# First MLP products in three passes of split operands, with the split of h2T on ScalarE and VectorE

## The chip, the cores and the metric

One core of a Trainium2 chip runs the whole program. Its engines work from queues of their own, in order: TensorE (PE in the profile; PEld is its weight load), VectorE (DVE), ScalarE (ACT), GpSimd (POOL) and SyncE (SP, which issues DMAs here). They meet at semaphores. The metric is the device time of one execution in microseconds (us).

## The reference

The input is x of shape (8, 512, 128): 8 sequences of 512 tokens with 128 channels.

```python
x = x + 0.5 * ffn(layernorm(x))     # two layers of local attention and a gated MLP
x = x + attn(layernorm(x))          # linear attention and an MLP
x = x + 0.5 * ffn(layernorm(x))

def layer(x, wqkv, qs, ksc, wo, lg, lb, w1, b1, w2, b2):    # in ffn, DEPTH = 2 times
    h = shift_token(x)                   # second half of the channels from the token before
    q, k, v = heads(split(h @ wqkv, 3))  # 8 heads of 64
    q, k = rotary(l2norm(q) * qs, l2norm(k) * ksc)
    x = x + local_attention(q, k, v) @ wo     # windows of 64, own and previous one
    h = shift_token(x)
    h = (h - mean(h)) / sqrt(var(h) + 1e-5) * lg + lb
    a, g = split(h @ w1 + b1, 2)         # 128 -> 2 * 341
    return x + (a * gelu(g)) @ w2 + b2
```

The change touches the product `h @ w1` in `layer` (341 columns for a, 341 for g).

## The kernel before

All sequences stay in SBUF. A unit is one sequence in one layer, so a sweep of `ffn` has 16 units (UNITS) and there are two sweeps (f = 0, 1), with the linear attention between them. `pipeline` runs 18 bodies in a sweep: body i does the attention of unit i (flag U0), the last tiles and the output projection of unit i - 1 (U1), and the MLP of unit i - 2 (U2). Bodies 0, 1, 15, 16 and 17 are written out; 2 to 14 are a hardware loop. From body 16 on U0 is off; in body 17 U2 alone is on. Each body has four steps s = 0..3, one for each tile of 128 tokens. Each engine has its own `body` in which its work for one step stands in a fixed order; nothing else sets the order.

PE in one step: products of k and q (`product`, three passes of split operands in f32r each: hi x hi, hi x lo, lo x hi), transposes of rot (`turn`), the product of v, mask and scores (L749, L758; the mask is added by a product with the identity), transposes of the probabilities (L705), the output projection `wo` into bank bM (L798), probabilities times V (L823).

The MLP of unit i - 2 lies among these. Step 0: DVE's statistics of h2, and POOL's rstd and shift. Step 1: ACT normalises (`hn`, L945), PE transposes hn into bank bV (L811), ACT copies that to SBUF (`h2T`, L951), and `hidden` (L679) makes two of six products with w1: chunk 0 of g into bV, chunk 1 of g into bM. Bank bM holds the result of `wo` until DVE has added it to Y (L1098, semaphore x1_done). Step 2: ACT's GELU of a chunk of g (L887) frees a bank, `hidden` puts the chunk of a into it, DVE gates the two (L1010, yT), and so on for three chunks: products 4, 2, 3 and 5. Step 3: the product with w2.

ACT's order in step 1: squares of k and q, copies of kT, qT and V, `hn`, the first half of the exponentials (L908), the copy of h2T, the logarithm and exponential that give the inverse norms (`roots`), the second half of the exponentials, the load of the GELU table, GELU, the copy of oT, GELU. DVE's: rotation of k (`turned(1)`), sums of squares, row maxima (L1068), two copies of pT (L1053), rotation of q (`turned(0)`, L1026 and L1029), x1 (L1098), the inverse norms (L1044 to L1048), reciprocals of the sums. POOL then multiplies rot by the inverse norms (L1240), which PE's next `turn` wants.

`w1` is a tile of its own, copied by a DMA of SP from `w1all` (both layers, scaled by lng) in each body. The mask of the scores lies in SBUF four times side by side.

Of the kernel before, what the change touches and what calls it, by code (L numbers as in the profile page):

```python
# [47 lines left out]
ZEROS, SETS = 8, 3 + 7 * DEPTH  # L48
EARLY_SETS = 3 + 6
# [17 lines left out]
def constants():  # L67
# [21 lines left out]
    mask = np.zeros((P, 2, 2, P), f)  # L89
    mask[:, :, :, :] = np.where(seen, 0.0, MASKED)[:, None, None, :]  # L90
    mask[:, 1, :, :] += np.where(c < WINDOW, MASKED, 0.0)[:, None, :]
# [26 lines left out]
def build(nc, t, out):  # L118
    with ExitStack() as ctx:  # L119
# [21 lines left out]
        w1 = sb("w1", [P, 2 * HID])  # L141
        w2 = sb("w2", [P, DEPTH, 3, D])
        ropeL = sb("ropeL", [P, DEPTH, TILES, 2, 2, DH])
        mask = sb("mask", [P, 2, 4 * P], BF16)
# [38 lines left out]
        h2T = sb("h2T", [P, N])  # L183
# [19 lines left out]
        mask32 = tables[:, 4 * TILES * DH:].rearrange("p (a n) -> p a n", a=2)  # L203
# [15 lines left out]
        n1T = h2T  # L219
# [30 lines left out]
        w1_in, w1_ready, g_done, yT_done = sem("w1_in"), sem("w1_ready"), sem("g_done"), sem("yT_done")  # L250
# [21 lines left out]
        def pipeline(eng, body, after={}):  # L272
# [7 lines left out]
            with eng.Fori(2, UNITS - 1) as i:  # L280
                body(i, True, True, True)
# [89 lines left out]
        def middle_pe(pe):  # L371
# [54 lines left out]
            def mlp(k, par, cur, nxt, prev):  # L426
                if cur:
                    pe.wait_ge(en2T, k + 1)
                    for c in range(AFC):
                        wait(pe, egelu, AFC * (k - 1) + c + 1)  # L430
                        nc.tensor.matmul(ps[:, 1 + c, :], wa1[:, c * P:(c + 1) * P], n1T[:, :], start=True, stop=True).then_inc(pw1, 1)
# [19 lines left out]
        def middle_act(act):  # L451
            def rows_out(ready, count, done):

                act.wait_ge(ready, count)
                nc.scalar.activation(n1T[:, :], ps[:, 0, :], ACT.Identity, bias=ab[:, :], scale=ag[:, :]).then_inc(done, 1)
# [141 lines left out]
        def _(sp):  # L597
            def body(f, i, U0, U1, U2):
                g0 = TILES * (UNITS * f + i)
                for s in range(TILES):  # L600
# [16 lines left out]
                    if s == 3 and U1:  # L617

                        wait(sp, w1_ready, 6 * (UNITS * f + i - 1))
                        layer = (i - 1) // SEQS  # L620
                        sp.dma_start(w1[:, :], w1all[:, bass.ds(layer, 1), :]).then_inc(w1_in, 16)

# [12 lines left out]
            load(tables, t["tables"], tables_in)  # L635
# [30 lines left out]
        def _(pe):  # L666
            def body(f, i, U0, U1, U2):
# [7 lines left out]
                def hidden(bank, c):  # L675
# [3 lines left out]
                    nc.tensor.matmul(bank[0:rows, :], w1[:, h * HID + off:h * HID + off + rows], h2T[:, :],  # L679
                                     start=True, stop=True).then_inc(w1_ready, 1)  # L680

                for s in range(TILES):
# [58 lines left out]
                    if qs:  # L741
# [85 lines left out]
                    if s == 1 and U2:  # L827
                        pe.wait_ge(h2T_evac, unit - 1)
                        pe.wait_ge(w1_in, 16 * (unit - 1))
                        hidden(bV, 0)  # L830
# [4 lines left out]
                        hidden(bM, 1)  # L835
                    if s == 2 and U2:
# [26 lines left out]

            pe.wait_ge(first_in, 16 * FIRST)
            pe.wait_ge(zeros_set, ZEROS)
            pe.wait_ge(w_lo, 1)
            for f in range(2):
                state_in(f, 0)
                pipeline(pe, lambda i, *parts: body(f, i, *parts), {0: after_first, 1: after_second} if f == 0 else {})
# [5 lines left out]
        def _(act):  # L875
            def body(f, i, U0, U1, U2):
# [13 lines left out]
                for s in range(TILES):  # L890
# [75 lines left out]
                    if s == 1 and U2:  # L966
                        gelu(0, bV, 1)
# [21 lines left out]
            for f in range(2):  # L989
                state_rows(f, 0)  # L990
                pipeline(act, lambda i, *parts: body(f, i, *parts), {0: after_first} if f == 0 else {})
# [5 lines left out]
        def _(dve):  # L997
            def body(f, i, U0, U1, U2):
# [15 lines left out]
                for s in range(TILES):  # L1014
# [188 lines left out]
            for half in range(2):  # L1203
# [132 lines left out]
```

## Time and profile before

| | |
|---|---|
| median of 3 runs | 1632.49 us (1631.92 to 1640.05) |
| the profiled execution: time, span from first to last instruction | 1633.45 us, 1631.7 us |
| granted TensorE clock, mean over the span | 0.954 |
| busy: PE, PEld | 1424.7 us (87%), 1101.0 us (67%) |
| busy: DVE, ACT, POOL | 1150.1 us (70%), 1140.0 us (70%), 952.5 us (58%) |

The profile is of one execution. A row of a timeline has the start, the time and the engine, the line of the kernel, the operation and its tiles (out<-in), how many instructions are merged in it (x4), and in brackets how long the engine had been idle and what ended that. One F32 product is two records of PE. The ends of PE's records are modelled, and records of neighbours overlap.

### The profile page before, as it was taken

To read this page: it belongs to the slowest core of one execution; us is meant where nothing else is said; L and a number is where in the kernel's file an instruction comes from. 1 tells how busy PE (TensorE), PEld (TensorE's weight loads), DVE (VectorE), ACT (ScalarE), POOL (GpSimd) and SP (SyncE) were. 2 spreads that over 40 slices of the span, in tenths; PEclk is the share of its full clock that TensorE was granted. 3 is DMA by queue.
4 is the path that set the end of the run, shared out by engine and by line. 5 is a ranking of instruction groups with operands and counts; after the bars stand their busy time and mean duration, and the time that the engine had idled before them with its cause. 6 is when DMAs were issued, how large, how long until landed. Compare 5 with 4: busy or idle time off the path is not lost. (4 is left out here: it accounts for less than half of the span.)

```text
span 1631.7 us, 43575 instructions
## 1 busy us (share of the span) xinstructions
PE 1424.7 (87%) x15128; PEld 1101.0 (67%) x15128; DVE 1150.1 (70%) x2380; ACT 1140.0 (70%) x3509; POOL 952.5 (58%) x838
## 2 busy tenths in 40 slices
PE   4669999999999999945869478999999999999984
PEld 2557777777777777734847357777777777777762
DVE  6997777777777777635745698777777777777752
ACT  2558888888888888832225267888888888888872
POOL 3456777777777777710000156777777777777761
PEclk8799999999999999977979789999999999999998
DMA  5111111111111111100000111111111111111111
GB/s 206 24 42 26 45 45 47 47 46 46 45 45 45 44 44 41 36 15 1 0 1 1 23 30 46 45 44 44 44 44 44 44 44 44 44 44 44 38 30 67
DMA packets 94277, 67.46 MB, mean 41 GB/s; under 512 B 73232, under 2 KB 73360, under 8 KB 94096
## 3 DMA queue, kind: packets, MB, share of 16 engines
q1 hardware_dynamic: 94224, 66.76, 15.8%
q8 instruction: 32, 0.52, 0.1%
q14 instruction: 21, 0.17, 0.0%
HBM read 7.34 MB, written 2.10 MB: 6 GB/s over the span
## 5 line engine op out<-in xcount | busy, mean ns | idle before, releaser
L1231 POOL TENSOR_TENSOR rot<-t,rot 128x512 f32<-128x512 f32 x256 | 327.3, 1279 | 189.4 <-DVE rot L1029 189.4
L1240 POOL TENSOR_TENSOR rot<-rot,rn 128x1024 f32<-128x1024 f32 x128 | 244.4, 1909 | 290.5 <-DVE rn L1048 283.8
L908 ACT ACTIVATE pr<-ps,nmax 128x128 f32<-128x128 f32 x1024 | 360.6, 377 | 67.6 <-DVE nmax L1068 67.6
L1258 POOL TENSOR_TENSOR pr<-pr,rs 128x512 f32<-128x512 f32 x256 | 261.1, 1041 | 86.7 <-DVE rs L1104 86.7
L1026 DVE TENSOR_TENSOR t<-ps,ropeL 128x512 f32<-128x512 f32 x256 | 175.2, 685 | 81.1 <-ACT sq L915 71.1
L691 PE MATMUL ps<-wqkv_hi,hT_hi 128*128 (+1 forms) x384 | 201.3, 524 | 30.2 <-DVE rot L1029 15.4
L908 ACT ACTIVATION_READ_ACCUMULATOR pr<-ps,nmax 128x1 f32 x1024 | 222.2, 217 | 0.0
L679 PE MATMUL ps<-h2T,w 128*128 128x512 f32 (+1 forms) x384 | 205.0, 631 | 16.5 <-ACT h2T L951 6.5
L1068 DVE TENSOR_REDUCE nmax<-ps 128x8 f32<-128x1024 f32 x128 | 156.3, 1221 | 42.4 <-PE ps L758 38.7
L823 PE MATMUL ps<-pT,Vm 128*64 128x64 f32 x2048 | 137.0, 232 | 44.7 <-DVE pT L1053 40.9
L1029 DVE TENSOR_TENSOR rot<-ps,ropeL 128x512 f32<-128x512 f32 x256 | 174.0, 680 | 0.0
L1010 DVE SCALAR_TENSOR_TENSOR yT<-ps,cols,gS 128x512 f32<-128x512 f32 (+1 forms) x96 | 71.6, 746 | 132.5 <-PE ps L679 130.1
L691 PE MATMUL ps<-wqkv_hi,hT_lo 128*128 (+1 forms) x384 | 157.2, 409 | 0.0
L691 PE MATMUL ps<-wqkv_lo,hT_hi 128*128 (+1 forms) x384 | 156.6, 408 | 0.0
L823 PEld LDWEIGHTS ps<-pT,Vm 128*64 128x64 f32 x2048 | 111.4, 140 | 64.4 <-issue 57.3
L1062 DVE TENSOR_REDUCE ss<-sq 128x16 f32<-128x1024 f32 x128 | 154.7, 1209 | 0.0
L698 PEld LDWEIGHTS ps<-ids,rot 128*128 128x128 f32 x1024 | 122.1, 145 | 40.4 <-POOL rot L1240 14.3
L698 PE MATMUL ps<-ids,rot 128*128 128x128 f32 x1024 | 143.7, 280 | 6.4 <-POOL rot L1240 4.8
L758 PE MATMUL ps<-kT,qT 64*64 64x128 f32 x4096 | 138.3, 273 | 8.0 <-ACT qT L923 7.7
L705 PE MATMUL ps<-ids,pr 128*128 128x128 f32 x1024 | 144.7, 279 | 0.0
L798 PE MATMUL ps<-wo,oT 128*128 (+1 forms) x1024 | 136.4, 276 | 3.1 <-DVE hT_lo L1111 3.1
L705 PEld LDWEIGHTS ps<-ids,pr 128*128 128x128 f32 x1024 | 111.7, 141 | 38.6 <-issue 33.8
(150 smaller groups left out, 2870.0 us busy)
## 6 DMA issues: line engine op xcount, KB each, us to landing
Vm<-Vs SPq DMA_DIRECT2D x224, 128.0 KB, 2.4
w<-w1all SPq DMA_DIRECT2D x32, 341.0 KB, 2.6
yst<-Y SPq DMA_DIRECT2D x32, 128.0 KB
h<-Y SPq DMA_DIRECT2D x32, 128.0 KB
yst<-Y SPq DMA_DIRECT2D x32, 112.0 KB
h<-Y SPq DMA_DIRECT2D x32, 112.0 KB
out<-X SPq DMA_DIRECT2D x8, 256.0 KB, 2.0
Y<-in_wqkv SPq DMA_DIRECT2D x2, 768.0 KB, 8.1
```

Source lines behind the costliest of these rows:

```text
L679: nc.tensor.matmul(bank[0:rows, :], w1[:, h * HID + off:h * HID + off + rows], h2T[:, :], start=True, stop=True).then_inc(w1_ready, 1)
L691: mm = nc.tensor.matmul((bQ, bK, bV)[n], h[:, s * P:(s + 1) * P], w[:, layer, n * INNER:(n + 1) * INNER].rearrange("p a n -> p (a n)"), st ...
L698: mm = nc.tensor.transpose(bT[n][:, c * P:(c + 1) * P], rot[:, ts, n, c * P:(c + 1) * P], eye[:, :])
L705: mm = nc.tensor.transpose(bT[b][:, n * P:(n + 1) * P], pr[:, tp % 2, 4 * b + n, :], eye[:, :])
L823: mm = nc.tensor.matmul(bT[0][head, pair * P + w * WINDOW:pair * P + (w + 1) * WINDOW], (Vs if w else Vm)[:, tp, pair * P + h * DH:pair * ...
L908: e = nc.scalar.activation(pr[:, ts % 2, b, :], bS[h][:, pair * P:(pair + 1) * P], ACT.Exp, bias=nmax[:, 4 * h + pair:4 * h + pair + 1], a ...
L1026: nc.vector.tensor_tensor(t1[:, n, :, :], bank.rearrange("p (h d) -> p h d", h=HEADS), cosines.unsqueeze(1).to_broadcast([P, HEADS, DH]), ...
L1029: nc.vector.tensor_tensor(rot[:, s, n, :].rearrange("p (h c d) -> p h c d", h=HEADS, c=2), bank.rearrange("p (h c d) -> p h c d", h=HEADS, ...
L1068: nc.vector.tensor_reduce(nmax[:, :], bS2, AX.X, ALU.max, negate=True).then_inc(nmax_ready, 1)
L1231: nc.gpsimd.tensor_tensor(rot[:, s, n, :], t1[:, n, :, :].rearrange("p h d -> p (h d)"), rot[:, s, n, :], ALU.add).then_inc(added[n], 1)
L1240: nc.gpsimd.tensor_tensor(both, both, rn[:, tn // 2, (tn % 2) * 2 * HEADS:(tn % 2 + 1) * 2 * HEADS] .unsqueeze(2).to_broadcast([P, 2 * HEA ...
L1258: nc.gpsimd.tensor_tensor(p4, p4, rs[:, 4 * b:4 * b + 4].unsqueeze(2).to_broadcast([P, 4, P]), ALU.mult).then_inc(pn_done, 1)
```

## The change

The six products with w1 become three passes each, with w1 and h2T split into a high part (rounded to f32r) and the rest. ACT's copy out of bV now makes h2T_hi and stands ahead of the exponentials. DVE then subtracts it from bV to make h2T_lo, between its copies of pT and its rotation of q in step 1. In step 1 the product in bM comes first, then that in bV; the GELUs keep their order and count accordingly. The split of w1 is made on ACT and POOL once for each layer and sweep, ahead of bodies 2 and 10, so the loop is cut in two there; SP's copies of w1 go. PE waits for the split where it first uses it in step 1. In the linear attention n1T moves from h2T to oT. The mask is kept once and read with a repeated row.

```diff
@@ pipeline
-            with eng.Fori(2, UNITS - 1) as i:
+            with eng.Fori(2, SEQS + 2) as i:
+                body(i, True, True, True)
+            after.get(SEQS + 1, nothing)()
+            with eng.Fori(SEQS + 2, UNITS - 1) as i:
                 body(i, True, True, True)
@@ SP, step 3
-                    if s == 3 and U1:
-
-                        wait(sp, w1_ready, 6 * (UNITS * f + i - 1))
-                        layer = (i - 1) // SEQS
-                        sp.dma_start(w1[:, :], w1all[:, bass.ds(layer, 1), :]).then_inc(w1_in, 16)
@@ PE, hidden
-                    nc.tensor.matmul(bank[0:rows, :], w1[:, h * HID + off:h * HID + off + rows], h2T[:, :],
-                                     start=True, stop=True).then_inc(w1_ready, 1)
+                    cut = slice(h * HID + off, h * HID + off + rows)
+                    nc.tensor.matmul(bank[0:rows, :], w1_hi[:, cut], h2T_hi[:, :], start=True, stop=False)
+                    nc.tensor.matmul(bank[0:rows, :], w1_lo[:, cut], h2T_hi[:, :], start=False, stop=False)
+                    nc.tensor.matmul(bank[0:rows, :], w1_hi[:, cut], h2T_lo[:, :], start=False, stop=True).then_inc(w1_ready, 1)
@@ PE, masks
-                                nc.tensor.matmul(bS[h][toks, :], eyeb[head, head], mask[head, 1 if s == 2 and w == 0 else 0, :],
+                                nc.tensor.matmul(bS[h][toks, :], eyeb[head, head], mask[head, 1 if s == 2 and w == 0 else 0, :].unsqueeze(1).to_broadcast([DH, PAIRS, P]),
@@ PE, step 1
-                        pe.wait_ge(h2T_evac, unit - 1)
-                        pe.wait_ge(w1_in, 16 * (unit - 1))
-                        hidden(bV, 0)
+                        pe.wait_ge(w1_hi_set, w1_set[0])
+                        pe.wait_ge(w1_lo_set, w1_set[0])
+                        pe.wait_ge(h2T_done, unit - 1)
                         if U1:
                             pe.wait_ge(x1_done, gP)
                         else:
                             pe.wait_ge(x1_done, g0 - TILES)
                         hidden(bM, 1)
+                        hidden(bV, 0)
@@ ACT, step 1
+                    if s == 1 and U2:
+                        act.wait_ge(h2T_ready, unit - 1)
+                        nc.scalar.copy(h2T_hi[:, :], bV).then_inc(h2T_evac, 1)
                     if qs:
                         exponentials(0)
-                    if s == 1 and U2:
-                        act.wait_ge(h2T_ready, unit - 1)
-                        nc.scalar.copy(h2T[:, :], bV).then_inc(h2T_evac, 1)
...
-                        gelu(1, bM, 2)
+                        gelu(1, bM, 1)
...
-                        gelu(0, bV, 1)
+                        gelu(0, bV, 2)
@@ ACT, ahead of bodies 2 and 10
+            def mlp_weights(f, layer):
+                if f == 0 and layer == 0:
+                    act.wait_ge(tables_set, SETS)
+                wait(act, w1_ready, 6 * (UNITS * f + SEQS * layer))
+                nc.scalar.copy(w1_hi[:, :], w1all[:, layer, :]).then_inc(w1_hi_set, 1)
@@ DVE, step 1, between the copies of pT and the rotation of q
+                    if s == 1 and U2:
+                        dve.wait_ge(h2T_evac, unit - 1)
+                        nc.vector.tensor_tensor(h2T_lo[:, :], bV, h2T_hi[:, :].bitcast(F32), ALU.subtract).then_inc(h2T_done, 1)
@@ DVE, start
-            for half in range(2):
-                nc.vector.tensor_copy(mask[:, :, half * 2 * P:(half + 1) * 2 * P], mask32).then_inc(tables_set, 1)
+            nc.vector.tensor_copy(mask[:, :, :], mask32).then_inc(tables_set, 1)
@@ POOL, ahead of bodies 2 and 10
+            def mlp_weights(f, layer):
+                pool.wait_ge(w1_hi_set, DEPTH * f + layer + 1)
+                nc.gpsimd.tensor_tensor(w1_lo[:, :], w1all[:, layer, :], w1_hi[:, :].bitcast(F32), ALU.subtract).then_inc(w1_lo_set, 1)
```

## Rows read from the trace of the kernel before

**Rows 1.** Busy time by stretch, one body: length, busy (x instructions), PEclk, DMA.
```profile
333.60:374.05 40.45, 39.25 (x450) 30.39 (x449) 30.05 (x58) 33.69 (x107) 29.51 (x26) 1.00 0.18 44
```
**Rows 2.** Timeline of ACT, the normalising activations of two neighbouring bodies.
```profile
371.70 1.76 ACT L945 ACTIVATE hn<-h,shift,rstd 128x128 f32<-128x128 f32 x4
...
412.15 1.75 ACT L945 ACTIVATE hn<-h,shift,rstd 128x128 f32<-128x128 f32 x4
```
**Rows 3.** Timeline of PE, end of step 1 and start of step 2.
```profile
374.44 0.60 PE L811 MATMUL ps<-ids,hn 128*128 128x128 f32 x4
...
377.06 1.98 PE L679 MATMUL ps<-h2T,w 128*128 128x512 f32 x4 [0.21 <-ACT h2T L951]
...
380.26 0.62 PE L698 MATMUL ps<-ids,rot 128*128 128x128 f32 x4
380.77 1.13 PE L679 MATMUL ps<-h2T,w 128*128 128x512 f32 x2
```
**Rows 4.** Timeline of DVE in the same body, steps 1 and 2.
```profile
374.84 1.27 DVE L1053 COPY pT<-ps 128x512 f32<-128x512 f32 x2
376.04 0.68 DVE L1026 TENSOR_TENSOR t<-ps,ropeL 128x512 f32<-128x512 f32 x1
...
377.23 0.27 DVE L1098 TENSOR_TENSOR Y<-ps,Y 128x128 f32 x1
...
382.23 0.75 DVE L1010 SCALAR_TENSOR_TENSOR yT<-ps,cols,gS 128x512 f32<-128x512 f32 x1 [3.28 <-PE ps L679]
```
**Rows 5.** Timeline of ACT in the same body, steps 1 and 2.
```profile
374.95 0.37 ACT L908 ACTIVATE pr<-ps,nmax 128x128 f32<-128x128 f32 x1 [1.50 <-DVE nmax L1068]
...
376.33 0.60 ACT L951 COPY h2T<-ps 128x512 f32<-128x512 f32 x1
...
380.02 0.69 ACT L887 ACTIVATE gS<-ps,cols 128x512 f32<-128x512 f32 x1
```
**Rows 6.** Timeline of POOL in the same body.
```profile
378.27 1.90 POOL L1240 TENSOR_TENSOR rot<-rot,rn 128x1024 f32<-128x1024 f32 x1 [4.52 <-DVE rn L1048]
```
**Rows 7.** Timeline of PE, one product of three passes (q in step 1).
```profile
368.50 0.49 PE L691 MATMUL ps<-wqkv_hi,hT_hi 128*128 x1
368.83 0.39 PE L691 MATMUL ps<-wqkv_lo,hT_hi 128*128 x1
369.06 0.39 PE L691 MATMUL ps<-wqkv_hi,hT_lo 128*128 x1
```
**Rows 8.** Timeline of PE in step 2, MLP products, mask and neighbours.
```profile
383.04 1.09 PE L679 MATMUL ps<-h2T,w 128*85 128x512 f32 x2
384.06 0.41 PE L749 MATMUL ps<-mask,eyeb 64*64 64x512 bf16 x4
...
385.76 1.02 PE L679 MATMUL ps<-h2T,w 128*128 128x512 f32 x2
386.62 0.60 PE L705 MATMUL ps<-ids,pr 128*128 128x128 f32 x4
...
389.13 1.09 PE L679 MATMUL ps<-h2T,w 128*85 128x512 f32 x2
```
**Rows 9.** One line's instructions, hT_lo: count, ns min/median/max, first and last start, forms.
```profile
L1111 DVE TENSOR_TENSOR hT_lo<-ps,hT_hi x32: 680/680/692, 16.3 to 1523.7; 128x512 fp32r<-128x512 f32 x32
```
**Rows 10.** One line's instructions, weight loads of the split products.
```profile
L691 PEld LDWEIGHTS ps<-wqkv_lo,hT_hi x384: 187/190/338, 17.3 to 1560.0; 128*128 128x128 f32 x192
```
**Rows 11.** Timeline of PE, body 17 of the second sweep.
```profile
1612.05 3.78 PE L679 MATMUL ps<-h2T,w 128*128 128x512 f32 x4 [0.68 <-ACT h2T L951]
```
**Rows 12.** Timeline of all engines, body 16 of the second sweep, step 1.
```profile
1579.91 0.37 ACT L908 ACTIVATE pr<-ps,nmax 128x128 f32<-128x128 f32 x1 [1.05 <-DVE nmax L1068]
...
1580.32 0.60 PE L811 MATMUL ps<-ids,hn 128*128 128x128 f32 x4
```
**Rows 13.** Timelines of DVE and POOL at the start.
```profile
16.35 0.69 DVE L1111 TENSOR_TENSOR hT_lo<-ps,hT_hi 128x512 fp32r<-128x512 f32 x1 [1.30 <-ACT hT_hi L972]
...
58.09 3.41 POOL L1278 TENSOR_TENSOR wqkv_lo<-Y,wqkv_hi 128x1536 fp32r<-128x1536 f32 x1
```

More of the change, by code:

```diff
@@ L47 @@
 FIRST, TABLES, HIDDEN, LATE = 2, 2, 2, 3
-ZEROS, SETS = 8, 3 + 7 * DEPTH
-EARLY_SETS = 3 + 6
+ZEROS, SETS = 8, 2 + 7 * DEPTH
+EARLY_SETS = 2 + 6
 AH, ADH, AF = 16, 8, 512
@@ L88, in constants @@
     seen = (a <= c) & (c <= a + WINDOW)
-    mask = np.zeros((P, 2, 2, P), f)
-    mask[:, :, :, :] = np.where(seen, 0.0, MASKED)[:, None, None, :]
-    mask[:, 1, :, :] += np.where(c < WINDOW, MASKED, 0.0)[:, None, :]
+    mask = np.zeros((P, 2, P), f)
+    mask[:, :, :] = np.where(seen, 0.0, MASKED)[:, None, :]
+    mask[:, 1, :] += np.where(c < WINDOW, MASKED, 0.0)
     hm = np.arange(P) // ADH
@@ L140, in build @@
         w1all = sb("w1all", [P, DEPTH, 2 * HID])
-        w1 = sb("w1", [P, 2 * HID])
+        w1_hi = sb("w1_hi", [P, 2 * HID], F32R)
+        w1_lo = sb("w1_lo", [P, 2 * HID], F32R)
         w2 = sb("w2", [P, DEPTH, 3, D])
         ropeL = sb("ropeL", [P, DEPTH, TILES, 2, 2, DH])
-        mask = sb("mask", [P, 2, 4 * P], BF16)
+        mask = sb("mask", [P, 2, P], BF16)
         cols = sb("cols", [P, COLUMNS])
@@ L182, in build @@
         hn = sb("hn", [P, TILES, D])
-        h2T = sb("h2T", [P, N])
+        h2T_hi = sb("h2T_hi", [P, N], F32R)
+        h2T_lo = sb("h2T_lo", [P, N], F32R)
         ff = sb("ff", [P, N])
@@ L218, in build @@
         nA = sq[:, N:2 * N].rearrange("p (t d) -> p t d", t=TILES)
-        n1T = h2T
+        n1T = oT[:, :, :].rearrange("p c n -> p (c n)")
         qkA = t1[:, :, :, :].rearrange("p a h d -> p (a h d)").rearrange("p (t c) -> p t c", t=TILES)
@@ L430, in mlp @@
                         wait(pe, egelu, AFC * (k - 1) + c + 1)
-                        nc.tensor.matmul(ps[:, 1 + c, :], wa1[:, c * P:(c + 1) * P], n1T[:, :], start=True, stop=True).then_inc(pw1, 1)
+                        nc.tensor.matmul(ps[:, 1 + c, :], wa1[:, c * P:(c + 1) * P], n1T, start=True, stop=True).then_inc(pw1, 1)
                 if nxt:
@@ L454, in rows_out @@
                 act.wait_ge(ready, count)
-                nc.scalar.activation(n1T[:, :], ps[:, 0, :], ACT.Identity, bias=ab[:, :], scale=ag[:, :]).then_inc(done, 1)
+                nc.scalar.activation(n1T, ps[:, 0, :], ACT.Identity, bias=ab[:, :], scale=ag[:, :]).then_inc(done, 1)
             def attention(j, cur, nxt, prev):
@@ L634, in _ @@
             load(wqkv_in[:, 0, :], t["wqkv"][:, 0, :], first_in)
-            load(tables, t["tables"], tables_in)
+            load(tables[:, 0:4 * TILES * DH + 2 * P], t["tables"], tables_in)
             load(vecs[:, :], t["vecs"].partition_broadcast(P), tables_in)
@@ L862, in after_second, with next_w1 @@
                 pe.wait_ge(w_lo, DEPTH)
+            w1_set = [0]
+            def next_w1():
+                w1_set[0] += 1
             pe.wait_ge(first_in, 16 * FIRST)
@@ L868, in _, with second @@
                 state_in(f, 0)
-                pipeline(pe, lambda i, *parts: body(f, i, *parts), {0: after_first, 1: after_second} if f == 0 else {})
+                def second():
+                    if f == 0:
+                        after_second()
+                    next_w1()
+                pipeline(pe, lambda i, *parts: body(f, i, *parts),
+                         {**({0: after_first} if f == 0 else {}), 1: second, SEQS + 1: next_w1})
                 if f == 0:
@@ L990, in _ @@
                 state_rows(f, 0)
-                pipeline(act, lambda i, *parts: body(f, i, *parts), {0: after_first} if f == 0 else {})
+                pipeline(act, lambda i, *parts: body(f, i, *parts),
+                         {**({0: after_first} if f == 0 else {}), 1: lambda: mlp_weights(f, 0), SEQS + 1: lambda: mlp_weights(f, 1)})
                 if f == 0:
@@ L1287, in _ @@
             pool.wait_ge(zeros_set, ZEROS)
+            def mlp_weights(f, layer):
+                pool.wait_ge(w1_hi_set, DEPTH * f + layer + 1)
+                nc.gpsimd.tensor_tensor(w1_lo[:, :], w1all[:, layer, :], w1_hi[:, :].bitcast(F32), ALU.subtract).then_inc(w1_lo_set, 1)
             for f in range(2):
-                pipeline(pool, lambda i, *parts: body(f, i, *parts), {0: after_first} if f == 0 else {})
+                pipeline(pool, lambda i, *parts: body(f, i, *parts),
+                         {**({0: after_first} if f == 0 else {}), 1: lambda: mlp_weights(f, 0), SEQS + 1: lambda: mlp_weights(f, 1)})
 _INPUTS = {
```

5 lines of the change are left out of this document (3 added, 2 removed).

## Prediction

> **What bounds the kernel now.** I read the busy times by stretch first, to find one regular body of the loop, then the timelines of all engines through that body, looking at each place where the matrix engine (PE) starts late. One body takes 40.45 us: the first normalising activation of two neighbouring bodies stands that far apart [rows 2]. PE is busy in 39.25 of these, ACT in 33.69, DVE in 30.05, POOL in 29.51 [rows 1]. That looks like a kernel in which every PE nanosecond counts. The reader should see in rows 3 to 6 that it isn't quite so in step 1, the only step in which PE stands still for long: the products of the MLP begin at 377.06 after 0.21 us of idle time, ended by ACT's copy of h2T (376.33 + 0.60 = 376.93, so 0.13 us from that end to the product) [rows 3, 5]. Over the same time DVE works without a break: two copies of pT from 374.84, the rotations from 376.04, the addition that makes x1 at 377.23 to 377.50 [rows 4], then three small operations that end the inverse norms, for which POOL has waited 4.52 us; POOL's multiplication ends at 380.17 and PE's transposes of rot start at 380.26 [rows 3, 6]. So in step 1 PE, DVE and POOL run nearly neck and neck, and what decides there is which of them the change makes later.
>
> **Part 1, the products themselves.** An F32 product is two records of PE, and in a stream with no wait it holds PE for 0.86 us (385.76 to the next start at 386.62); alone, from start to end, 1.09 (383.04, 389.13) [rows 8]. Three passes of split operands exist already, for q, k and v: starts 0.33 and 0.23 us apart, the last 0.39 long, so 0.95 alone and 3 x 0.23 = 0.69 in a stream [rows 7]. The price of a product falls by 0.17 in a stream and by 0.14 alone. If nothing else moved, six products in each body would give back about 1 us.
>
> A third pass brings a third weight load. A load takes 0.19 us [rows 10], less than the 0.23 between two starts [rows 7], and weight loads are busy in 30.39 of 40.45 us [rows 1]: I count them at nothing. The Trainium skill (Perfetto Trace Analysis, Identifying the Most-Contended Engine) holds the other reading: matmul busy time is a poor measure, and TensorE's room is judged by how busy its weight loads are. By that rule this change loads PE more, not less; the trace agrees with it only so far that busy time overstates PE here. What it would give stands below as a rival.
>
> **Part 2, the new step on DVE and the order of the first two products.** ACT's copy (now h2T_hi) stands ahead of the first exponentials. It can start when PE's transposes end, 374.44 + 0.60 = 375.04 [rows 3], so about 375.1, where the exponentials started at 374.95 [rows 5]. They start some 0.6 later (375.1 plus 0.5 of ACT's queue), but the copy no longer lies between the two halves and its 0.5 is given back: the second half, the table load and the first GELU come 0.1 to 0.2 later. Queued behind this wait on ACT are all of these; the first GELU ends at 380.71 before [rows 5], 380.9 after, and PE comes to the product that wants it only at about 381.5, so that costs nothing.
>
> h2T_hi is there at 375.7, before DVE has finished the pT copies (374.84 + 1.27 = 376.11) [rows 4], so DVE doesn't wait. The subtraction of 128x512 out of PSUM is the operation that makes hT_lo: 0.68 us [rows 9], of which 0.60 shows in the pitch of DVE's queue (two copies take it from 374.84 to 376.04) [rows 4]. It stands ahead of the rotations, so these, x1 and the inverse norms each come 0.60 later: x1 ends at 378.10.
>
> Here lies the point. Before, the first product of the pair was that of bank bV, which needs h2T alone, and its 0.86 us covered the wait for x1, which bank bM must have. Now the product in bM goes first. It can't start before 378.10 + 0.13 = 378.23, though h2T_lo was ready at 376.7. PE idles some 1.3 us. Six passes then end at 378.23 + 0.33 + 4 x 0.23 + 0.39 = 379.87; before, the pair ended at 377.06 + 1.98 = 379.04 [rows 3]. Step 2 begins **0.83 us later**. What is late next: POOL's multiplication ends 0.60 later, at 380.77, but PE wants it at 380.26 + 0.83 = 381.09, so POOL has become free of blame by 0.3.
>
> **Part 3, step 2.** The four other products give time back. The first of them ended 1.02 after the transposes before it (380.88 to 381.90) [rows 3], part of it waiting for the GELU that ended at 380.71; that wait is gone, and a stream's 0.69 stands for it: -0.33. The second waits for DVE's gating operation (382.23 + 0.75 = 382.98, product at 383.04) [rows 4, 8]; that operation follows the product before, so it moves with it, and the product's own length falls from 1.09 to 0.95: -0.14. The third -0.17, the fourth, alone after the small products, -0.14. Sum for a body: +0.83 - 0.33 - 0.14 - 0.17 - 0.14 = **+0.05 us**. ACT's and DVE's operations behind these products wait for the products, so they follow. Steps 3 and 0 have no such product and I see no wait there that changes. There are 14 full bodies in each of two sweeps: 28 x 0.05 = +1.4.
>
> **Part 4, the ends of the sweeps.** In body 16 there are no rotations to wait for, but the exponentials would now wait for the transposes: from 1579.91 to 1580.32 + 0.60 + 0.5 + 0.1 = 1581.5, with 0.5 given back, so the GELU comes 1.1 later; the four products that follow return 0.6 to 0.7. +0.4 each, +0.8 for two [rows 12]. In body 17 all is one chain: the pair took 3.78 us there, twice its usual time, and GELU began after both products [rows 11]. Now h2T_lo adds 0.72, the three passes (0.95, less than twice as long there: about 1.65) end at 1614.4 instead of 1615.8, and GELU starts then. PE must still stream the other product, so the next starts some 1.2 earlier, and four shorter products add 0.1 each. I take -1.5 (between -0.5 and -2), -3 for two.
>
> **Part 5, the rest.** The w1 split runs four times: a subtraction of 682 columns on POOL is 682/1536 of the 3.41 us of the wqkv split, 1.5 us, and a copy on ACT before it [rows 13]. POOL stood idle 4.52 us in step 1 [rows 6], which covers most of it; without that cover 1.5 each. I take +0.4 in all, between 0 and 6. SyncE loses 32 copies of w1 and their waits; no idle time of an engine that I found was ended by them: 0. The mask is read with a repeated row instead of four copies: the same 512 columns, 0 taken; the records of the four concurrent products last 0.41 us [rows 8], and if a repeated read ran at half the rate, 0.2 for each of 128 groups would cost 26 us. Less mask at the start shortens DVE's work ahead of hT_lo, where DVE already waits 1.30 us for ACT [rows 13]: 0. The loop split in two has the same bodies and one jump fewer: 0; where a jump falls may move a body by 0.1 to 0.3 us either way.
>
> **The sum.** +1.4 + 0.8 - 3 + 0.4 = -0.4 us. The profiled execution took 1633.45 (its span of 1631.7 and 1.75 around it), 0.96 above the median 1632.49. So 1633.05 for it, and 1632.1 for the median; I say **1632**. About 0.5% (8.2 us) is what a measurement of this kernel can tell from no change.
>
> **Rivals.**
> *A, the likeliest (58%): the wait for x1 eats the gain.* A body changes by -0.2 to +0.25 us, by the doubts on the wait's length and on DVE's pitch: 1626 to 1639.
> *B, faster (20%): the wait for x1 is shorter than I think*, because the DVE chain of step 1 comes earlier once ACT's order changes. For it: PE is busy 97% of a body [rows 1]. Against it: DVE is shown working without a break up to x1 [rows 4]. With no wait at all, POOL bounds next: its +0.60 instead of +0.83 gives -0.18 a body, 1627; with POOL also out of the way, -1.0 a body: 1632 - 31 = 1601.
> *C, slower (15%): step 2 doesn't give back.* If the GELU and gating chain there, not PE, set the times, the +0.83 stays. For it: PE waits in step 2 for both. Against it: both start from products that get shorter. At full price 28 x 0.8 = 22 us: 1654; it decides from 0.3 us a body on, when less than two thirds return.
> *D, slower (5%): the mask read with a repeated row is slow:* 1632 + 26 = 1658.
> *E, slower (2%): weight loads bound PE*, so 0.19 for each of six added loads comes to the path: 28 x 1.14 = 32 us: 1664. The rows speak against it (0.19 under 0.23).
> Faster by more than 0.5%: B less the 2% in which POOL holds it at 1627, 18%. Slower: C, D and E, 22%, less 2% in which C stays under its point: 20%. The rest, 62%, is no change that can be told. The range reaches into B and C until about 2 in 10 are left out: 1615 to 1650.
>
> **What would show it.** In a body's timeline after: PE idle about 1.3 us before the MLP products of step 1, ended by DVE's addition to Y; x1 0.6 later against pT's copies; three passes 0.23 apart; the body still 40.4 to 40.6 us. If PE doesn't idle there, B is right; if the products of step 2 begin 0.8 later and still end 0.5 later or more, C; if the mask products' records grow past 0.41, D; if starts of the passes are more than 0.3 apart, E. The prediction is wrong above all if x1 isn't what the first product waits for.

## The result, and the profile after

The changed kernel takes **1646.28 us** (median of 21 runs, 1636.64 to 1654.18) against 1634.42 (21 runs, 1631.92 to 1642.59) for the kernel before on the same chips. The ratio is 1.0058, with a 95% interval of 1.0041 to 1.0074: slower by 0.6%, where no change was forecast. The profiled execution has a span of 1645.2 us against 1631.7, so 13.5 us are to be explained.

The first view is the timeline of one regular body after the change, the counterpart of [rows 2 to 6, 8]. Its normalising activations start at 377.09, so 5.39 us are to be taken off to compare a time with the body shown before. Lines of PE, then DVE, ACT and POOL:

```profile
381.95 0.29 PE L825 MATMUL ps<-pT,Vs 128*64 128x64 f32 x4
383.63 0.47 PE L680 MATMUL ps<-h2T_hi,w_hi 128*128 128x512 f32 x1 [1.40 <-DVE Y L1123]
383.94 0.40 PE L681 MATMUL ps<-h2T_hi,w_lo 128*128 128x512 f32 x1
384.18 0.40 PE L682 MATMUL ps<-h2T_lo,w_hi 128*128 128x512 f32 x1
...
387.41 0.40 PE L682 MATMUL ps<-h2T_lo,w_hi 128*128 128x512 f32 x1
...
389.62 0.41 PE L751 MATMUL ps<-mask,eyeb 64*64 64x512 bf16 x4
...
381.42 0.68 DVE L1099 TENSOR_TENSOR h2T_lo<-ps,h2T_hi 128x512 fp32r<-128x512 f32 x1
...
383.21 0.28 DVE L1123 TENSOR_TENSOR Y<-ps,Y 128x128 f32 x1
...
387.95 0.75 DVE L1031 SCALAR_TENSOR_TENSOR yT<-ps,cols,gS 128x512 f32<-128x512 f32 x1 [3.49 <-PE ps L682]
...
380.46 0.59 ACT L962 CAST h2T_hi<-ps 128x512 fp32r<-128x512 f32 x1 [1.61 <-PE ps L813]
...
384.26 1.91 POOL L1264 TENSOR_TENSOR rot<-rot,rn 128x1024 f32<-128x1024 f32 x1 [5.13 <-DVE rn L1069]
```

PE stands still for 1.40 us before the pair, and DVE's addition to Y (383.21 + 0.28 = 383.49) ends the stall 0.14 later. The passes start 0.23 apart, and the mask products' records are 0.41 long as before. All this was foretold. Now the same kernel by windows: three stretches of one body (335.30 to 377.09), then the whole of the next. Columns: length, busy us (x instructions) of PE, weight loads, DVE, ACT, POOL, then PEclk, DMA share, GB/s.

```profile
335.30:341.70 6.40, 4.53 (x84) 4.01 (x83) 6.37 (x10) 4.75 (x21) 2.05 (x2) 1.00 0.19 41
341.70:345.10 3.40, 3.25 (x8) 2.60 (x9) 0.69 (x5) 3.37 (x9) 2.62 (x2) 0.50 0.00 0
345.10:377.09 31.99, 31.65 (x368) 26.02 (x370) 23.59 (x46) 25.85 (x81) 24.87 (x24) 1.00 0.17 37
377.09:417.41 40.32, 37.95 (x458) 31.52 (x461) 30.64 (x59) 33.63 (x108) 29.52 (x27) 1.00 0.17 36
```

The two bodies issue the same work, yet the first takes 41.79 us and the second 40.32. In the first there is a stretch of 3.4 us, from the end of the stall on, with a granted clock of 0.50, the lower of the two levels, 1.2 GHz in place of 2.4. PE's timeline there shows what it does to the pair:

```profile
341.85 0.77 PE L680 MATMUL ps<-h2T_hi,w_hi 128*128 128x512 f32 x1 [1.40 <-DVE Y L1123]
342.42 0.63 PE L681 MATMUL ps<-h2T_hi,w_lo 128*128 128x512 f32 x1
342.84 0.63 PE L682 MATMUL ps<-h2T_lo,w_hi 128*128 128x512 f32 x1
...
345.26 0.40 PE L693 MATMUL ps<-wqkv_hi,hT_lo 128*128 x1
```

The stall before it is the same 1.40, but passes start 0.42 apart instead of 0.23. The clock is at 0.50 from 341.70 on, and the pair's first pass starts only at 341.85: here it fell while PE stood still. The lengths of all bodies, from the starts of the normalising activations (an asterisk where the body holds such a stretch):

```
body    2      3      4      5      6      7      8      9      10     11     12     13     14     15     16
sweep 1 41.41* 41.95* 40.36  41.86* 40.32  41.79* 40.32  40.30  41.89* 39.92  41.79* 40.24  41.80* 37.63  39.55*
sweep 2 41.86* 40.34  40.33  41.87* 40.33  41.89* 40.31  40.32  41.90* 39.94  40.26  40.27  40.26  37.62  34.37*
```

Of the 28 full bodies 11 have one, and each costs about 1.55 us (41.87 against 40.33): **17 us**. The stall itself is in all of them, 1.40 us long in 23 and 1.80 in five, of which three have a stretch at 0.50. In the eleven the clock falls between 0.2 us before the end of the stall and 0.45 after it, in one 1.45 after. Before, no full body showed a clock under 1.00; they took 40.45 in sweep 1 and 40.77 in sweep 2. Body 16 grew from 36.38 to 39.55 and from 31.27 to 34.37. PE's timeline there, one line of before and then two of after:

```profile
700.44 1.12 PE L679 MATMUL ps<-h2T,w 128*128 128x512 f32 x2 [1.42 <-ACT gS L887]
```
```profile
710.17 0.69 PE L680 MATMUL ps<-h2T_hi,w_hi 128*128 128x512 f32 x1 [2.16 <-ACT gS L900]
710.66 0.63 PE L681 MATMUL ps<-h2T_hi,w_lo 128*128 128x512 f32 x1
```

PE's wait for the GELU grew from 1.42 to 2.16, and the products behind it ran at 0.50.

The span then adds up. Bodies 2 to 15: +9.4 in sweep 1 and +0.7 in sweep 2, which is 17 of clock less some 7 by which the undisturbed bodies became shorter. Body 16: +3.2 and +3.1. Body 17: -2.4, and -1.1 up to the end in sweep 2. Start and middle: -0.7 and +1.4. Together +13.5.

### The profile page after: what moved, and what is told of

The parts are those of the page before. It is cut to its first block and busy times, and to the rows that moved or that the text cites. A ratio compares the mean times of both kernels' runs of the same rounds, so it can differ in the third digit from the quotient of the medians.

```text
span 1645.2 us, 43436 instructions
## 1 busy us (share of the span) xinstructions
PE 1404.0 (85%) x15320; PEld 1151.4 (70%) x15320; DVE 1168.2 (71%) x2411; ACT 1144.1 (70%) x3513; POOL 959.1 (58%) x842
## 5 line engine op out<-in xcount | busy, mean ns | idle before, releaser
L693 PE MATMUL ps<-wqkv_hi,hT_hi 128*128 (+1 forms) x384 | 182.0, 474 | 26.9 <-DVE rot L1050 15.9
L825 PE MATMUL ps<-pT,Vm 128*64 128x64 f32 x2048 | 136.3, 231 | 39.8 <-DVE pT L1074 35.9
L680 PE MATMUL ps<-h2T_hi,w_hi 128*128 128x512 f32 x192 | 93.6, 487 | 55.0 <-DVE Y L1123 42.4
L760 PEld LDWEIGHTS ps<-kT,qT 64*64 64x64 f32 x4096 | 116.2, 133 | 25.2 <-issue 18.6
```

The lines of the kernel that those rows point to most:

```text
L693: mm = nc.tensor.matmul((bQ, bK, bV)[n], h[:, s * P:(s + 1) * P], w[:, layer, n * INNER:(n + 1) * INNER].rearrange("p a n -> p (a n)"), st ...
L760: mm = nc.tensor.matmul(bS[h][toks, pair * P:(pair + 1) * P], qT[head, pair, toks], kT[head, pair, ts * P + w * WINDOW:ts * P + w * WINDOW ...
L825: mm = nc.tensor.matmul(bT[0][head, pair * P + w * WINDOW:pair * P + (w + 1) * WINDOW], (Vs if w else Vm)[:, tp, pair * P + h * DH:pair * ...
```

## The experiments

Theory I: the stall before the pair is what lets the clock fall, so whatever takes PE's idle time away, moved work or filling, ends the short stretches at 0.50. Rival P: the passes themselves, or their weight loads, bring the clock down. Two further theories were about the undisturbed bodies, which were shorter than those of before although PE stalls in them: J, the cut of the loop moves them; W, the 32 copies of w1 cost time before. Clocks and bodies below are those of the profiled execution.

**1. The product in bV first again.** It needs no x1, and covers the wait for it.

```diff
+                        hidden(bV, 0)
                         if U1:
                             pe.wait_ge(x1_done, gP)
                         else:
                             pe.wait_ge(x1_done, g0 - TILES)
                         hidden(bM, 1)
-                        hidden(bV, 0)
@@ ACT
-                        gelu(1, bM, 1)
+                        gelu(1, bM, 2)
...
-                        gelu(0, bV, 2)
+                        gelu(0, bV, 1)
```

> The changed kernel with the first two products in the old order: the one in bank bV, which needs only the split h2T, ahead of the wait for x1, then the one in bM. Theory I (idle): the stall of 1.4 us that PE has before these products in the changed kernel is what lets the granted clock fall to 0.50 for 3.4 us in 11 of 28 full bodies, 1.55 us each; here the stall is under 0.5 us, no full body shows 0.50, all take 40.1 to 40.4 us, and the time is 1620 to 1628 us, below the kernel before. Theory P (passes): the clock falls because three f32r passes load PE less than the F32 product did, wherever they stand; then bodies of 41.8 us stay, about as many as in the changed kernel, and the time is 1636 to 1648.

Measured: 1632.66 us, ratio 0.9982 (0.9968 to 0.9995). Full bodies take 40.1 us (39.8 to 40.0 in the second loop), none with a clock under 1.00. PE's timeline in one of them, then windows of body 17 of sweep 1 and of the last stretch of the program:

```profile
374.73 0.47 PE L680 MATMUL ps<-h2T_hi,w_hi 128*128 128x512 f32 x1
...
376.04 0.50 PE L680 MATMUL ps<-h2T_hi,w_hi 128*128 128x512 f32 x1 [0.37 <-DVE Y L1123]
...
378.71 0.66 PE L700 MATMUL ps<-ids,rot 128*128 128x128 f32 x4 [0.30 <-POOL rot L1264]
```
```profile
726.14:773.18 47.04, 27.06 (x113) 21.00 (x114) 23.61 (x83) 10.34 (x17) 2.44 (x2) 0.62 0.00 1
1602.61:1630.20 27.59, 15.56 (x46) 10.80 (x46) 5.43 (x8) 7.33 (x11) 2.44 (x2) 0.50 0.12 45
```

The stall shrank to 0.37 and the drops went with it. But the time missed the 1620 to 1628 that was expected, because the gain was lost at the ends of the sweeps: body 17, 42.17 after the change, takes 47.04 here, and the last stretch 27.59 instead of 22.09, most of it at 0.50. There GELU waits for both products again [rows 11]. POOL is the next to be waited for (0.30).

**2. One F32 product each, everything else as after.** The products take the whole F32 operands; the low parts are made and waited for, but not used.

```diff
-                    nc.tensor.matmul(bank[0:rows, :], w1_hi[:, cut], h2T_hi[:, :], start=True, stop=False)
-                    nc.tensor.matmul(bank[0:rows, :], w1_lo[:, cut], h2T_hi[:, :], start=False, stop=False)
-                    nc.tensor.matmul(bank[0:rows, :], w1_hi[:, cut], h2T_lo[:, :], start=False, stop=True).then_inc(w1_ready, 1)
+                    nc.tensor.matmul(bank[0:rows, :], w1_hi[:, cut], h2T_hi[:, :], start=True, stop=True).then_inc(w1_ready, 1)
```

> The changed kernel, but each MLP product is one F32 product again (operands kept in F32; the subtractions are still made, at the same places, and their results not used). Order, waits and DVE's added subtraction as in the changed kernel. Theory I: the stall of 1.4 us is there, so some bodies show a granted clock of 0.50 in step 1 although no f32r pass is in the MLP; a body without it takes about 41.4 us (40.45, plus 1.17 that the pair ends later, less 0.15 for a GELU no longer waited for), so 1665 to 1685 in all. Theory P: no full body shows 0.50, and the time is about 1660 (28 x 1.0 more than before).

Measured: 1667.02 us, ratio 1.0192 (1.0162 to 1.0222). Undisturbed bodies take 41.3 us (40.9 in part of the second loop); 5 of the 28 take 42.9 to 43.05. PE's timeline in one of these five (the four records are the pair, which takes 1.98 at full clock [rows 3]), then windows of its 0.50 stretch and of the whole next body:

```profile
301.67 3.50 PE L680 MATMUL ps<-h2T_hi,w_hi 128*128 128x512 f32 x4 [1.40 <-DVE Y L1121]
```
```profile
301.95:305.35 3.40, 3.40 (x5) 1.33 (x4) 0.33 (x2) 2.89 (x6) 3.05 (x2) 0.50 0.00 0
...
338.10:379.42 41.32, 38.91 (x452) 30.47 (x455) 30.66 (x59) 33.78 (x108) 29.48 (x27) 1.00 0.16 35
```

The same stall of 1.40 and the same fall of the clock, with no split pass in the pair: rival P falls. And 41.3 against 40.33 is what the passes are worth in a body: 1.0 us, the "about 1 us" of Part 1.

**3. The addition that makes x1 moved up on DVE,** to right behind the subtraction that makes h2T_lo, ahead of the rotations.

```diff
                         nc.vector.tensor_tensor(h2T_lo[:, :], bV, h2T_hi[:, :].bitcast(F32), ALU.subtract).then_inc(h2T_done, 1)
+                    if s == 1 and U1:
+                        dve.wait_ge(wo_ready, gP)
+                        nc.vector.tensor_tensor(yt(i - 1, s), bM[:, 0:D], yt(i - 1, s), ALU.add).then_inc(x1_done, 1)
...
-                    if U1:
+                    if U1 and s != 1:
```

> The changed kernel with one move on DVE: in step 1 the addition that makes x1 stands right behind the subtraction of h2T, ahead of the rotation of q, so PE's first product, still that in bM, is released 1.2 us earlier. Theory I: PE's stall before the pair is 0.2 to 0.5 us, no full body shows a clock of 0.50, bodies take 40.1 to 40.4 us, bounded by POOL's multiplication of rot, and the time is 1620 to 1628. Theory P: drops in some ten bodies stay, 1636 to 1648.

Measured: 1624.13 us, ratio 0.993 (0.9907 to 0.9952). No full body has a clock under 1.00; they take 40.1 us. PE's timeline:

```profile
376.26 0.48 PE L680 MATMUL ps<-h2T_hi,w_hi 128*128 128x512 f32 x1 [0.20 <-DVE Y L1102]
...
380.05 0.66 PE L700 MATMUL ps<-ids,rot 128*128 128x128 f32 x4 [0.76 <-POOL rot L1267]
```

The stall is down from 1.40 to 0.20 and the drops are gone, but a body shortens by only 0.2: PE comes 1.2 earlier to the transposes of rot and waits 0.76 there for POOL. Body 16 still has its stretch at 0.50 in sweep 1 (39.56 us), but no longer in sweep 2 (31.74).

**4. The stall filled.** Six passes more into bV, between the waits for h2T_lo and x1, overwritten by the product that follows. They add work and take no wait away.

```diff
+                        for n in range(2):
+                            for w, h, start, stop in ((w1_hi, h2T_hi, True, False), (w1_lo, h2T_hi, False, False), (w1_hi, h2T_lo, False, True)):
+                                nc.tensor.matmul(bV, w[:, HID:HID + P], h[:, :], start=start, stop=stop)
                         if U1:
                             pe.wait_ge(x1_done, gP)
...
                         hidden(bM, 1)
                         hidden(bV, 0)
```

> The changed kernel with six more f32r passes on PE (a product made twice into bank bV, and overwritten) between the wait for the split h2T and the wait for x1. Nothing else moves. Theory I: PE is no longer idle while it waits for x1, so no full body shows 0.50, though the products begin no earlier: bodies take 40.3 us, the time is 1626 to 1632. Theory P: passes of the same kind don't help, drops stay, 1636 to 1648.

Measured: 1633.48 us, ratio 0.9983 (0.9965 to 1.0001), a little above the 1626 to 1632 that was expected. PE's timeline (the first of the six, and the first pass of the pair), then windows of the stretch around the pair and of the whole body:

```profile
377.71 0.47 PE L835 MATMUL ps<-h2T_hi,w_hi 128*128 128x512 f32 x1
...
379.18 0.39 PE L680 MATMUL ps<-h2T_hi,w_hi 128*128 128x512 f32 x1
```
```profile
378.50:382.00 3.50, 3.50 (x17) 2.78 (x16) 1.14 (x6) 3.47 (x11) 2.27 (x2) 1.00 0.00 0
372.55:412.87 40.32, 39.34 (x464) 32.63 (x467) 30.65 (x59) 33.63 (x108) 29.54 (x27) 1.00 0.17 36
```

This isolates the clock. The pair starts no earlier in its body than after (6.63 against 6.54 us from the body's start), the body is 40.32 as the undisturbed ones, and not one of the 28 has a clock under 1.00. Work worth nothing made the kernel 12.8 us faster than the change alone, and its slowest run (1636.07) lies below the fastest of the changed kernel (1636.64). In the profiled executions bodies 2 to 15 of the two sweeps are 16.9 us shorter, which is the 17 of the clock; body 16 gains 3.7, and the start and the last stretch lose 5.1. With experiments 2 and 3 this shows theory I: without the idle time the clock does not fall there. The idle time is needed for the fall but does not bring it each time, as 17 of the 28 bodies after the change have the stall and a clock of 1.00. The Trainium skill (TensorE: Matmul & The Clock Gate, A second HAM failure mode: psum-queue depth-cycling) tells of a kernel whose PE idles briefly and often between groups of products, and which loses throughput to a clock that goes down and up; these traces agree, with 1.40 us of idle time in a body and 1.55 us lost in each of the 11 bodies whose clock fell.

**5. As 3, and in bodies 16 and 17 the copy of h2T between the two halves of the exponentials,** where it stood before; full bodies keep the new place.

```diff
-                    if s == 1 and U2:
+                    def h2T_out():
                         act.wait_ge(h2T_ready, unit - 1)
                         nc.scalar.copy(h2T_hi[:, :], bV).then_inc(h2T_evac, 1)
+
+                    if s == 1 and U2 and U0:
+                        h2T_out()
                     if qs:
                         exponentials(0)
+                    if s == 1 and U2 and not U0:
+                        h2T_out()
```

> The version with x1 early, and one more edit: where the body has no rotation (bodies 16 and 17), ACT's copy of h2T stands between the two halves of the exponentials, as in the kernel before. Theory I (idle): in body 16 the GELU then comes about 1 us earlier, PE's stall before the third product shrinks from 2.2 to about 1.3 us, the granted clock stays at 1.00 through that body's products, and the body takes 36.5 us instead of 39.6 in the first sweep; the time is 1 to 4 us below the version with x1 early alone. Theory P (passes): the clock still falls in body 16, nothing changes by more than 1 us.

Measured: 1617.3 us, ratio 0.9881 (0.9854 to 0.9908). That is 6.8 below experiment 3, where 1 to 4 were expected; the two profiled spans differ by 3.7. Windows of body 16 of sweep 1 here; and, from the kernel after, body 16 of sweep 1:

```profile
688.85:724.64 35.79, 16.31 (x182) 13.44 (x182) 14.68 (x40) 11.80 (x32) 7.25 (x11) 0.82 0.04 8
```
```profile
700.98:740.53 39.55, 19.02 (x182) 15.30 (x182) 14.68 (x40) 11.82 (x31) 7.26 (x11) 0.75 0.03 7
```

Experiment 3 alone left this body at 39.56, so in sweep 1 ACT's order in step 1 was its whole loss: 35.79 here, against 36.38 before. In sweep 2 body 16 had no stretch at 0.50 in experiment 3 already (31.74 after 34.37), though PE's wait for the GELU was 2.16 there too; ACT's order takes it to 30.69 (31.27 before). That wait is 0.76 here. The clock is 1.00 through its MLP products; PE's busy time falls from 19.02 to 16.31 for the same 182 matmuls.

**6. As 5, with the product in bV first,** to test what the order does once PE no longer waits for x1. The edit is that of 1 on top of 5.

> The version with x1 early and the late copy, with the product in bank bV ahead of that in bM again. If POOL's multiplication of rot, not the order of the products, bounds a full body (40.1 us in both versions run so far), the full bodies stay at 40.1 us. In body 17 GELU has to wait for both products: 1.5 to 4 us longer at the end of each sweep. 3 to 8 us above the same version with bM first. If the order decided, the full body would change by 0.3 us or more.

Measured: 1626.9 us, ratio 0.9933 (0.9905 to 0.9961). Full bodies take the same 40.1 as in 5. Windows of body 17 of sweep 1 and of the last stretch:

```profile
726.39:771.58 45.19, 24.80 (x113) 19.02 (x114) 23.60 (x83) 10.33 (x17) 2.44 (x2) 0.66 0.00 1
1598.08:1625.70 27.62, 15.56 (x46) 10.80 (x46) 5.43 (x8) 7.33 (x11) 2.44 (x2) 0.50 0.12 45
```

In 5 these two took 42.52 and 21.90. In full bodies the order of the pair no longer matters, POOL sets the time there; at the ends bM first is worth 2.7 and 5.7 us, and another 1.6 and 1.2 in body 16. In all the kernel is 9.6 us above 5, where 3 to 8 were expected. This is the gain that Part 4 foretold for body 17, but larger than its 1.5 each, as the clock is lower too: 0.66 and 0.50 here, 0.75 and 0.73 in the same two stretches of 5.

**7. The kernel before with its loop cut in two,** and nothing else of the change.

```diff
-            with eng.Fori(2, UNITS - 1) as i:
+            with eng.Fori(2, SEQS + 2) as i:
+                body(i, True, True, True)
+            with eng.Fori(SEQS + 2, UNITS - 1) as i:
                 body(i, True, True, True)
```

> The kernel before, with its loop cut in two at body 10 as in the changed kernel, and nothing else. In the kernel before, the full bodies of the second sweep take 40.77 us and those of the first 40.45; PE's first pass after the loop's jump ends 0.80 us after the products before it in the second sweep and 0.50 in the first. Theory J (jump): the difference is where the code of the jump lies, so with the loop cut the second sweep's bodies take 40.4 to 40.5 and the time falls by 3 to 5 us. Theory W: it belongs to the copies of w1 by SP, which the change removed; then 40.77 stays.

Measured: 1629.32 us, ratio 0.9946 (0.9928 to 0.9964). Bodies take 40.28 in the first loop and 40.2 in the second, in both sweeps. Two places of the kernel before moved. PE's first pass behind the loop's jump, of before in sweep 2; then, in the cut kernel, PE's product and DVE's gating operation behind it:

```profile
1120.58 0.29 PE L823 MATMUL ps<-pT,Vs 128*64 128x64 f32 x4
1121.17 0.49 PE L691 MATMUL ps<-wqkv_hi,hT_hi 128*128 x1 [0.31 <-issue]
```
```profile
337.61 1.13 PE L681 MATMUL ps<-h2T,w 128*128 128x512 f32 x2
...
338.88 0.75 DVE L1012 SCALAR_TENSOR_TENSOR yT<-ps,cols,gS 128x512 f32<-128x512 f32 x1 [3.09 <-PE ps L681]
```

This wait for issue, which ten bodies of sweep 2 have (those of 40.76 us and more), is gone when the loop is cut. And the gating operation starts 0.14 after the product's end (338.74) where it took 0.33 before (381.90 to 382.23) [rows 3, 4]. Together these are the 0.17 and 0.5 us by which the bodies shortened. Over bodies 2 to 15 of both sweeps that is 9.5 us; the span gains only 4.2, mostly because body 17 of sweep 1 took 50.09 instead of 44.55, much of it at a clock of 0.50. The medians differ by 8.3 (1637.62 for the kernel before on this chip, where its runs reach from 1630.64 to 1643.28). So J is right and W is not: this kernel still makes the 32 copies. Why a cut loop issues sooner no run shows.

**8. As 5, and the inverse norms early:** ACT's roots ahead of the copy of h2T, and DVE's three small operations between x1 and the rotations, so that POOL can start sooner.

```diff
+                    if s == 1 and U0:
+                        roots(0)
                     if s == 1 and U2 and U0:
                         h2T_out()
...
-                    if s == 1 and U0:
-                        roots(0)
@@ DVE, behind the addition for x1
+                    if s == 1 and U0:
+                        inverse_norms()
@@ DVE, further down
-                    if s == 1 and U0:
-                        inverse_norms()
```

> The version with x1 early and the late copy, with the inverse norms of step 1 made earlier: ACT's logarithm and exponential ahead of the copy of h2T, where ACT waits 1.6 us, and DVE's three small operations ahead of the rotation of q. In the version with x1 early PE waits 0.76 us for POOL's multiplication of rot. If that multiplication is what bounds a full body, PE's wait for it goes, the body falls from 40.1 to 39.4 to 39.8 us, and the time is 1604 to 1616. If something else stands right behind it (the GELU ahead of the third product), the body falls by less than 0.2.

Measured: **1600.98 us, ratio 0.9779 (0.9754 to 0.9803)**, the best of all, faster than both kernels and below the 1604 to 1616 that was expected. The list of PE's waits (us in total, times, longest), of experiment 3 and then of this one, and windows of one body of each loop of this one:

```profile
PE ps L700 <- POOL rot L1267: 25.7, 34, 1.6
```
```profile
PE ps L680 <- DVE Y L1107: 8.8, 30, 1.0
...
PE ps L700 <- POOL rot L1272: 0.9, 2, 0.4
```
```profile
365.07:404.59 39.52, 38.36 (x458) 31.58 (x461) 30.64 (x59) 33.69 (x108) 29.51 (x27) 1.00 0.17 36
602.45:641.91 39.46, 38.27 (x458) 31.57 (x461) 30.58 (x59) 33.67 (x108) 29.52 (x27) 1.00 0.14 31
```

The wait for POOL is gone, and a body takes 39.5 us.

**9. The F32 kernel before with the loop cut and the early inverse norms,** to see whether 8 needs the split at all. On top of 7, ACT's roots go ahead of its first exponentials and DVE's inverse norms behind the copies of pT:

```diff
@@ ACT
+                    if s == 1 and U0:
+                        roots(0)
                     if qs:
                         exponentials(0)
...
-                    if s == 1 and U0:
-                        roots(0)
@@ DVE
                             pT_copy(1)
+                    if s == 1 and U0:
+                        inverse_norms()
...
-                    if s == 1 and U0:
-                        inverse_norms()
```

> The kernel before (F32 products, no split) with the loop cut in two and the inverse norms of step 1 made early, on ACT ahead of the exponentials and on DVE ahead of the rotation of q. It tells what the three passes are worth once nothing waits for x1 or rot. If the split gives what its passes save on PE (about 1 us a body), full bodies here take 40.1 to 40.4 us against 39.5 in the split version with the same moves, and the time is 1624 to 1630. If the early norms alone gave that version its gain, bodies take 39.5 to 39.7 us here too, and the time is about 1603.

Measured: 1626.05 us, ratio 0.9942 (0.9916 to 0.9968). Windows of one body of the first loop and of two neighbours in the second:

```profile
369.07:409.45 40.38, 39.16 (x452) 30.39 (x455) 30.14 (x58) 33.80 (x108) 29.52 (x27) 1.00 0.18 44
1330.77:1370.99 40.22, 39.04 (x452) 30.39 (x455) 30.07 (x58) 33.80 (x108) 29.50 (x27) 1.00 0.19 46
1370.99:1410.28 39.29, 38.93 (x452) 30.33 (x455) 29.02 (x58) 33.70 (x108) 29.56 (x27) 1.00 0.18 46
```

Hardly better than the loop cut alone (0.9946): PE is busy 39.16 of 40.38 us in the first loop, and early norms bring nothing there (40.28 in 7). In the first loop 40.38 against 39.52 is the gain of the passes, 0.9 us a body, once nobody waits for x1 or POOL. In the second loop five full bodies of this kernel take 39.3. They differ in one small operation of DVE early in step 1, the scaling of the sums of squares. Here it is in the body of 40.22 us, with POOL's operation beside it, and then in that of 39.29:

```profile
1331.54 1.32 DVE L1041 TENSOR_SCALAR ss<-ss 128x32 f32<-128x32 f32 x1
1331.55 1.27 POOL L1233 TENSOR_TENSOR rot<-t,rot 128x512 f32<-128x512 f32 x1
...
1371.76 0.18 DVE L1041 TENSOR_SCALAR ss<-ss 128x32 f32<-128x32 f32 x1
```

The long one ends at 1332.86, 0.04 after POOL's operation. In all five bodies of 39.3 this operation takes 0.18, in nearly all the others 1.21 to 1.33, and so it is with the one body of 39.28 in experiment 7 and with the two of 39.92 and 39.94 after the change. The 1.1 us lie on DVE's way to x1 and the rotations. So the 0.9 us for the passes compares bodies of one kind: an F32 body without this delay (39.3) is as short as a split body with it (39.5). No experiment moved the operation, and why it is short in these few bodies is open.

## Why the prediction was wrong

**The step that failed** is the price of the stall in Part 2: "PE idles some 1.3 us. [...] Step 2 begins 0.83 us later." Place, cause and size were right (1.40 us, ended by DVE's addition to Y; the pair ends 0.84 later). What it charged was the idle time and nothing more. It left out that the matrix engine can come out of such a stall at half its clock, 0.50 for 3.4 us in 11 of 28 bodies, 1.55 us each: 17 us, more than the whole difference of 13.5. The body that the argument used showed a clock of 1.00 [rows 1], and that was carried over to a body with a new hole in it. Yet a row that Part 4 used had the lower level in it: the pair of [rows 11], of which it says only that it took twice its usual time. The window around that pair, in the kernel before:

```profile
1612.00:1616.00 4.00, 3.78 (x4) 1.18 (x4) 0.00 (x0) 1.41 (x2) 0.00 (x0) 0.50 0.00 0
```

PE had stood idle for 12.47 us there until 1610.29, and the pair that takes 1.98 at a clock of 1.00 took 3.78 at 0.50. Experiment 4 is the proof for the full bodies: the hole filled, the loss is gone.

Point by point:

- *Part 1, the passes:* right. Starts are 0.23 apart, and the gain is 1.0 us a body (experiment 2) or 0.9 (8 against 9). Rival E fell: weight loads became busier, 31.52 us of a body against 30.39 [rows 1], and the body no longer. The rule of the Trainium skill that was weighed there (Perfetto Trace Analysis, Identifying the Most-Contended Engine) judges TensorE's room by its weight loads; the traces do not bear out the longer body that the rival made of it, as 41.3 us with F32 products (weight loads 30.47) became 40.33 with the passes.
- *Part 3, the give-back of step 2:* right, and rival C with it refuted. After the transposes and the third product the lag is 0.52 (0.50 foretold); the gating operation behind it then starts 0.17 sooner than foretold, which experiment 7 puts down to the loop cut.
- *The sum for a body, +0.05:* right against the cut loop, 40.33 to 40.28. Against before it is -0.13 in sweep 1 and -0.44 in sweep 2, because **the loop cut**, taken at 0 with a doubt of 0.1 to 0.3, gives 0.17 and 0.5. This second mis-sized term hid part of the loss: bodies 2 to 15 of both sweeps are 9.5 us shorter in experiment 7.
- *Part 4, body 16:* +0.4 foretold, +3.2 and +3.1 measured. The direction was right and the GELU did come later; again the clock was left out. Experiment 5 takes all of it back, in sweep 1 by ACT's order alone; in sweep 2 the clock had stayed up in experiment 3 already. *Body 17:* -1.5 each foretold, -2.4 and -1.1 measured: right in sign and on average (-1.75), with one of the two outside its bounds.
- *Part 5:* start and middle together +0.7 for +0.4. Mask records stayed at 0.41: rival D fell.
- *Rival B* named the right next bound. With x1 out of the way POOL holds PE up by 0.76 (experiment 3, 1624), and with POOL out of the way too the kernel stands at 1601 (experiment 8), the figure that the rival had worked out. That they meet is partly luck: its 28 bodies at 1.05 make 29 us and not 31, and the loop cut, which it took at 0, has a part in the 1601.

Left open: why the same stall drops the clock in 11 bodies here and in 5 with F32 products, and not in the others. The runs of the changed kernel spread over 17.5 us, and their mean clock goes with it, from 0.949 in the four of 1636.64 to 1637.46 us to 0.934 to 0.941 in those above 1644. So the number of drops probably differs from one execution to the next, but only one of them has a timeline.

## What to carry to other kernels

A new stall of the matrix engine has two prices: the idle time, and what the products behind it cost if the granted clock falls; work both out, the second from rows at the lower level, and compare the sum with the price of filling or moving the hole. When a product gets cheaper, look for the operation that its old length covered (here x1, then POOL's multiplication) and move that up in the same edit: the split alone lost 0.6%, with two operations moved up on DVE and two moved on ACT it won 2.2%, the cut of the loop included. Time a control that has only the layout of the new code, since cutting the loop alone was worth 0.5%.

## What the runs showed of the hardware

- A stall of PE of 1.40 us (1.80 in five bodies), in bodies in which PE is busy 38 of 40 us, came with 3.4 us at 0.50 in 11 of 28 bodies, and in 5 of 28 with F32 products; passes started 0.42 apart in it instead of 0.23. Bodies with a stall of 0.20 to 0.61 there (experiments 1 and 3) showed none.
- Six added passes that nobody reads made a kernel 12.8 us faster, by closing that stall.
- The same code of a body lost 0.31 us of issue time behind the loop's jump in ten bodies of one sweep and in none of the other, and DVE took up a result 0.14 or 0.33 us after its product, depending only on whether the loop was cut.
- A scaling of 128x32 numbers on DVE, 0.18 us by itself, took 1.2 to 1.3 us beside an operation of POOL and ended with it (1332.86 and 1332.82), in nearly every body of both kernels; where it did not, the body of experiment 9 was 0.9 us shorter.
